# A graph layer with edge-conditioned messages: node windows 2 to 11 wide by a list, and 12 more tiles picked by one-hots

## What was changed

`span_of` reads the width of a round from a list of 25 entries. The number of picked tiles by width is changed too. Round by round (before, after):

| rounds | width before | width after |
|---|---|---|
| 0, 1 | 3 | 2 |
| 2 | 4 | 2 |
| 3, 4 | 4 | 3 |
| 5 | 5 | 3 |
| 6, 7 | 5 | 4 |
| 8 to 10 | 6 | 5 |
| 11, 12 | 7 | 6 |
| 13 | 7 | 7 |
| 14, 15 | 8 | 7 |
| 16 | 8 | 8 |
| 17, 18 | 9 | 8 |
| 19 | 9 | 9 |
| 20, 21 | 10 | 9 |
| 22 | 10 | 10 |
| 23, 24 | 11 | 11 |

The widths add up to 175 before and 154 after. Picked tiles go from 473 to 485, gathers from 311 to 299: one fewer in each of rounds 2, 5, 14, 15, 17, 18, 20, 21, 22 and 24, and two fewer in round 23.

```diff
+SPANS = (2,) * 3 + (3,) * 3 + (4,) * 2 + (5,) * 3 + (6,) * 2 + (7,) * 3 + (8,) * 3 + (9,) * 3 + (10,) + (11,) * 2
+
+
 def span_of(r):
-    return 3 + (r + 1) // 3
-
-
-PICKS_OF = {3: (11, 11), 4: (11, 10), 5: (10, 10), 6: (10, 10), 7: (10, 10), 8: (10, 9), 9: (9, 9), 10: (9, 8), 11: (8, 8)}
+    return SPANS[r]
+
+
+PICKS_OF = {2: (11, 11), 3: (11, 10), 4: (10, 10), 5: (10, 10), 6: (10, 10), 7: (10, 10), 8: (10, 9), 9: (9, 9), 10: (9, 9), 11: (9, 9)}
...
-SPAN_MOST = span_of(NR - 1)
+SPAN_MOST = max(SPANS)
```

## The computation

```python
h = relu(layernorm(x))                                   # 3125 x 16
hid = silu(edge_attr @ W1 + b1)                          # 100000 x 64
We = (hid @ W2 + b2).reshape(-1, 16, 16)
msg = einsum('ei,eio->eo', h[src], We)
aggr = segment_sum(msg, dst) / max(count(dst), 1)
out = x + silu(layernorm(aggr + h @ root + bias) * ln_w + ln_b + h)
```

## The kernel as it stood

| | us |
|---|---|
| time, median of 3 runs | 488.28 (487.27 to 489.17) |
| the profiled execution: time | 489.39 |
| the profiled execution: span | 487.6 |
| PE busy | 448.2 (92%) |
| VectorE busy | 382.6 (78%) |
| GpSimd busy | 340.9 (70%) |
| ScalarE busy | 294.4 (60%) |

### One profiled run, no edit

The page is one execution under the profiler, slowest core; times in us unless marked ns, Lnnn a source line. Parts: engine busy times, 40 slices in busy tenths (PEclk is TensorE's granted clock), DMA queues, the critical chain, the costliest instruction groups (busy, mean ns, idle before and its releaser), DMA issues.

```text
span 487.6 us, 13553 instructions
## 1 busy us (share of the span) xinstructions
PE 448.2 (92%) x4827; PEld 395.2 (81%) x4827; DVE 382.6 (78%) x1294; ACT 294.4 (60%) x397; POOL 340.9 (70%) x322
## 2 busy tenths in 40 slices
PE   3377999999999999999999999999999999997782
PEld 2266999999899899988988988988888989884572
DVE  6465678889888888888878878878878878666785
ACT  6038666667767676666766666666666657643402
POOL 1677777777777777777777877778778878786000
PEclk9998999999999999999999999999999999999985
DMA  5555434443434434343342432432432231000000
GB/s 166 157 129 164 134 108 100 127 104 88 126 94 108 104 87 116 84 99 85 83 110 58 102 82 56 113 71 50 96 76 50 51 82 18 7 7 7 2 2 17
DMA packets 28875, 40.48 MB, mean 83 GB/s; under 512 B 7961, under 2 KB 14276, under 8 KB 28794
## 3 DMA queue, kind: packets, MB, share of 16 engines
q1 hardware_dynamic: 17668, 35.91, 25.1%
q0 software_dynamic: 9952, 2.57, 7.0%
q10 hardware_dynamic: 1174, 0.97, 0.8%
HBM read 38.72 MB, written 0.69 MB: 81 GB/s over the span
## 4 chain that ended last, share of the span: by engine, by line
POOL 69%; issue 21%; DVE 6%; PE 1%; DMA 1%; DVEq 1%; POOLq 0%; ACT 0%
POOL mx L398 69%; DVE acc L871 2%; PE picked L713 1%; DVE acc L999 1%; DMA prod<-pick_src 1%; DMA mx<-x_table,src_sb 1%; DVEq L863 0%; PE hps L713 0%; POOLq L121 0%; DVE span_lo L775 0%; DVE sq L740 0%; DVE cen L739 0%; DVE stat L741 0%; DVE src_hl L758 0%; DVE stat L738 0%
## 5 line engine op out<-in xcount | busy, mean ns | idle before, releaser
L398 POOL DMA_INDIRECT mx<-x_table,src_sb x311 | 339.7, 1092 | 107.6 <-issue 92.4
L569 PE MATMUL picked<-pick_hi,hot 128*128 128x208 f16 x946 | 189.1, 255 | 13.4 <-DVE hot L811 8.0
L590 PE MATMUL sums<-prod,hid 128*65 128x80 f32 (+8 forms) x1568 | 191.3, 260 | 5.4 <-DVE prod L847 4.5
L569 PE MATMUL picked<-pick_lo,hot 128*128 128x208 f16 x946 | 188.4, 254 | 0.0
L820 DVE TENSOR_REDUCE mx<-picked 128x32 f32<-128x416 f32 (+1 forms) x246 | 139.9, 569 | 37.1 <-PE picked L569 33.9
L590 PEld LDWEIGHTS sums<-prod,hid 128*65 128x65 f32 x1568 | 159.7, 138 | 9.6 <-DVE prod L847 4.2
L441 ACT ACTIVATE s_sb<-sums 65x480 f32<-65x480 f32 (+5 forms) x206 | 107.8, 533 | 85.0 <-PE sums L590 81.7
L871 DVE TENSOR_TENSOR acc<-z_sb,acc 128x4 f32 (+8 forms) x784 | 110.2, 165 | 24.3 <-issue 6.9
L569 PEld LDWEIGHTS picked<-pick_hi,hot 128*128 128x128 f16 x946 | 93.4, 99 | 38.1 <-issue 36.9
L847 DVE TENSOR_TENSOR prod<-mx,within 128x512 f32<-128x512 f32 (+8 forms) x98 | 105.0, 1071 | 9.8 <-DMA mx<-x_table,src_sb 8.3
L569 PEld LDWEIGHTS picked<-pick_lo,hot 128*128 128x128 f16 x946 | 93.2, 99 | 2.0 <-issue 0.3
(11 more groups left out here) (95 smaller groups left out, 96.6 us busy)
## 6 DMA issues: line engine op xcount, KB each, us to landing
pix<-pick_table SPq DMA_DIRECT2D x24, 320.0 KB
pix<-pick_table SPq DMA_DIRECT2D x24, 287.5 KB
mx<-x_table,src_sb POOLq DMA_INDIRECT x311
pix<-pick_table SPq DMA_DIRECT2D x12, 288.0 KB
ea<-edge_t SPq DMA_DIRECT2D x48, 66.0 KB
pix<-pick_table SPq DMA_DIRECT2D x12, 258.8 KB
pix<-pick_table SPq DMA_DIRECT2D x7, 352.0 KB
pix<-pick_table SPq DMA_DIRECT2D x7, 316.2 KB
```

What stands on the lines that cost most here:

```text
L398: pool.indirect_dma_start(out=mx[:, n % MXB * TB + t, :], out_offset=None, in_=x_table, in_offset=bass.IndirectOffsetOnAxis(ap=src_sb[:, a ...
L569: last = nc.tensor.matmul(to, hot[n % HOTB][:, c, at:at + P], part[:, c, :, :], start=(c == 0 and part is pick_hi), stop=(c == 1 and part ...
L590: last = nc.tensor.matmul(sums[g % SUMB][0:HX, (t - first) * cols:(t - first + 1) * cols], hid[:, n % HB * TB + t, :], product(n)[:, t, :, ...
```

## On the chip

The edit saved 3.7% of the run time.

| | before | after |
|---|---|---|
| time, median | 488.66 us (487.27 to 489.17, 4 runs) | 470.12 us (469.75 to 470.84, 4 runs) |
| the profiled execution: time / span | 489.39 / 487.6 us | 470.36 / 468.0 us |
| last hidden activation starts | 430.16 us | 418.05 us |
| last gather starts | 448.4 us | 424.2 us |
| last product on VectorE starts | 455.52 us | 437.21 us |

The ratio is 0.9627, with a 95% interval of 0.9602 to 0.9651: 18.5 us less. The hidden activation is ScalarE's silu over the hidden layer of one batch; the last one marks the point from which two to three batches are left to add up. The general path ran in neither kernel: no matmul of it is in either trace, and the 48 matmuls more than before (4875 for 4827) are the 12 tiles more that are picked, at exactly four each.

The account below looks back on a forecast made before the run. TensorE was taken to bound the middle, GpSimd's gathers the last batches. TensorE's net 11 us plus 4 us of closed wait gave 15 us off, about the gathers' 17: 474 us, range 468.5 to 480 us, faster 0.91.

Parts of the forecast that it names:

- TensorE's net saving: TensorE's matmuls: outer products about 11 us less, second product 5 us less, twelve more picked tiles 4.7 us back; net 11 us.
- The forecast price of the picks: Twelve more tiles picked by one-hots on TensorE, four matmuls each at about 0.099 us: 4.7 us added.
- No gain of the outer products in rounds 0 to 4: Outer products on TensorE: below width 5 a column costs almost nothing, so narrower rounds 0 to 4 bring nothing.
- a time of 470 us: Whole kernel: the time forecast if the outer products shrink in the early rounds too.
- The wait at the end: Last batches, waiting for gathers: perhaps 4 us of TensorE's 6.0 us idle time at 420 to 460 us closes.
- The closing part: End of the kernel: the closing 28 us were forecast not to change.
- The gathers' share: GpSimd's gathers: twelve fewer, ten of them from round 14 on, at 1.39 us each: 17 us less.
- VectorE loses more in the products than it gains in maxima: VectorE: work falls more in the products than it rises in maxima, and it stays below TensorE; no size given.
- A second limit at 17 us: GpSimd's gathers beside TensorE: they allow about 17 us off, against a forecast sum of 15 us.
- The way to the other side: Some 128-edge group exceeds its round's new width, so the serial general path runs; two or more such rounds: near 495 us.

## Review

### Why the prediction was right

The kernel became 18.5 us faster (488.66 to 470.12 us), for 474 us forecast, because both of its limits moved together. TensorE reached the last hidden activation, ScalarE's silu for the last batch, 12.1 us earlier, and the last gather started 24.2 us earlier (448.4 to 424.2 us), so that TensorE and no longer GpSimd's gathers set the end. With the widths alone changed the kernel took 475.55 us, with the picked tiles alone 486.92 us: the widths carry 13.1 us of the gain, and the shift to picks carries 5.4 us once the widths are narrow.

- **TensorE's net saving, forecast 11 us: right.** The forecast took 11 us off the outer products, 5 us off the second product, and put 4.7 us back for 12 tiles more. The first went from 191.3 to 179.8 us (11.5), the second from 42.9 to 38.3 us (4.6). Ahead of the last hidden activation TensorE was busy for 408.05 us before and 396.79 us after, 11.3 us less. The forecast price of the picks was somewhat high: with them alone moved, TensorE's work ahead of that point grew by 3.4 us and the point came 2.2 us later; with narrow widths already in place the two were 3.1 and 2.4 us.
- **No gain of the outer products in rounds 0 to 4: nearly right.** In the changed kernel an instruction takes 0.084 to 0.085 us at widths 2, 3 and 4 alike. With the old widths put back in rounds 0 to 5 the outer products took 1.6 us more, of which the step from 5 to 4 in round 5 explains 64 x 0.01 = 0.6 us; in the first two rounds width 3 took 0.089 us an instruction. The median of the whole kernel rose by 2.4 us. The forecast had tied a time of 470 us to outer products that shrink in the early rounds too. The time came out at 470 us, but not for that reason.
- **The wait at the end, forecast 4 us of 6: the mis-sized term.** Between the last hidden activation and the last product the span shrank from 25.4 to 19.2 us, by 6.2 us. With the picks alone moved and the old widths it is 19.2 us too, and with the widths alone it is 27.7 us, so this is the wait for gathers. The forecast took it from TensorE's idle time in one window of 40 us, and that understates it. TensorE's idle time in this stretch fell by only 4.5 - 0.7 = 3.8 us, close to the 4 us forecast, since while it waited it also ran matmuls that after the change stand behind the last product (147 of them there before, 165 after). There they lengthen nothing that the traces show: that last part took 30.3 us with 147 matmuls (the widths alone) and 30.1 us with 165 (the picks alone).
- **The closing part, forecast not to change: not quite.** From the last product to the end the span shrank from 32.1 to 30.8 us. Over eight traces that part is the shorter the later TensorE's clock falls to 1.2 GHz in it, so these 1.3 us go with the clock, and for the forecast they are luck.
- **The gathers' share, forecast 17 us: too small, 24.2 us.** The count alone is 12 x 1.39 = 16.7 us. The other 299 x (1.092 - 1.067) = 7.5 us come from shorter gathers. A gather that starts inside one of VectorE's products takes 1.46 us on average, and 77 of 79 such gathers end 0.82 us after the product's end; undisturbed one takes 0.95 us. The products themselves shrank from 105.0 to 93.9 us. The widths alone, with all 311 gathers, brought the last one forward by 11.9 us. The forecast treated the two limits as independent, though the widths relieve both. The Trainium skill (SBUF — State Buffer, "SBUF: two separate sides") says that a VectorE operation with two SBUF inputs and a GpSimd operation that reads SBUF take one pair of ports by turns, the second to start waiting for the whole of the first. The trace agrees where the product comes first: a gather that started 0.05 us into a product of 1.63 us took 2.40 us in place of 0.95. It does not show the other direction: a product that started while a gather was under way took its usual 1.62 us. The short folds of VectorE, which read two SBUF inputs as well, held up no gather either: a gather that ran beside folds and maxima, but no product, took 0.95 us.
- **VectorE loses more in the products than it gains in maxima: right.** The products took 11.1 us less, the maxima 3.9 us more (139.9 to 143.8 us), and VectorE's busy time fell from 382.6 to 372.1 us, below TensorE's 435.9.
- **A second limit at 17 us, so about 15 us in all: right in kind.** That neither engine is the only limit is shown from both sides. With the picks of before on narrow widths the chain that ended last stayed 69% on GpSimd and VectorE waited 18.7 us for gathers. With the new picks on wide widths the chain went to TensorE, the last gather started 19 us earlier, and at most 6 us of time came off. Of the changed kernel's twelve shifted tiles, the six of the last rounds alone give 470.18 us and the six of the earlier rounds alone 471.86 us; five more on top of the twelve give 471.82 us.
- **The way to the other side, that some tiles no longer fit: did not come about.** TensorE ran 48 matmuls more, all of them picks, so no tile went through the general path.

The sizes of all this are read from one profiled execution of each kernel, and repeated runs of the kernel before lie between 485.55 and 489.81 us, so differences of 1 to 2 us between the variants are not settled.

### What to carry to other kernels

When two engines end at nearly the same time, work out for each when it would end after the change, and take the later. The gain then lies between the two: here 12 us for TensorE, 24 us for the gathers, 18.5 us measured. Read the wait from the dates of the work that waits, not from the idle time of an engine that has other work to fill it with. Then ask whether the saving on one engine also speeds the other, as shorter VectorE products did for the gathers here. A stream of DMA issues that nothing holds back ends after its count times its mean spacing, wherever issues are taken out of it: six taken out late or early put the last gather at 429.3 and 430.6 us. Once it ends before it is needed, taking out more brings nothing: five fewer still gave 471.82 us for 470.12. Cut a narrow matmul only down to the width where its duration stops falling: here 64 columns. Below it little is left to gain: with the old widths back in the six early rounds the kernel took 472.48 us for 470.12, and over half of what that added to the matmuls was in the second product.

### What the runs showed of the hardware

- fp32 matmuls with 65 stationary columns in a steady stream took 0.084 to 0.086 us an instruction at 64 moving columns and 0.084 to 0.085 us at 32 and 48, 0.095 us at 80, and 0.010 to 0.014 us more for each further 16 columns. In the first two rounds 48 columns took 0.089 to 0.091 us.
- Indirect DMA issues on GpSimd lasted 0.95 us undisturbed, with 0.30 us between one and the next. One that started inside a two-input product on VectorE ended 0.82 us after the product, so that it lasted up to 2.40 us beside a product of 1.63 us; one that had begun when the product started lasted 0.96 us. With the products 11 us shorter in all, 311 of them took 12 us less.
- TensorE's clock fell to 1.2 GHz 15.8 to 19.0 us behind the last product, and the part from that product to the end took 32.5 us with the earliest fall and 30.2 us with the latest.
